# Feed-forward quantising of consecutive half tiles interleaved step by step, with two operand buffers and the rounding and transposes one unit later

**Trace summary.** How to read it: one execution, slowest core, us unless ns; L and a number is a source line. 1 busy time by engine, 2 the same in 40 slices (tenths; PEclk the granted TensorE clock), 3 DMA queues, 4 the chain that set the end, 5 groups by cost and what they waited for, 6 DMA issues and landing times.

```text
span 4368.4 us, 59116 instructions
## 1 busy us (share of the span) xinstructions
PE 3327.2 (76%) x21180; PEld 1750.2 (40%) x21180; DVE 2758.8 (63%) x6518; ACT 1538.8 (35%) x3108; POOL 1743.3 (40%) x2542
## 2 busy tenths in 40 slices
PE   5558887778768887688776887678886778778876
PEld 3323443444434444354343443344443344434324
DVE  6844584856749566584656747486583856749437
ACT  2214333333323433233333333333333333333342
POOL 2621262633526244361543515354262633526216
PEclk8779888898979988899888998889897899879987
DMA  1022101121020210202102111112101121020210
GB/s 61 1 61 65 37 3 37 35 66 37 3 71 1 66 37 3 71 3 64 37 9 66 39 40 27 38 34 66 37 3 37 35 66 37 3 70 1 72 23 10
DMA packets 96908, 160.62 MB, mean 37 GB/s; under 512 B 13904, under 2 KB 33232, under 8 KB 95568
## 3 DMA queue, kind: packets, MB, share of 16 engines
q1 hardware_dynamic: 94704, 155.76, 13.9%
q10 hardware_dynamic: 1888, 0.84, 0.1%
HBM read 81.05 MB, written 58.72 MB: 32 GB/s over the span
## 4 chain that ended last, share of the span: by engine, by line
PE 34%; DVE 27%; POOL 14%; issue 12%; ACT 6%; DMA 5%; SPq 1%; POOLq 0%; ACTq 0%; DVEq 0%; another core or an unknown queue 0%
DVE NM L1480 7%; POOL HQ L756 4%; PE PS L1003 3%; PE PS L814 3%; PE PS L849 3%; DMA BIG<-content_parts_d 3%; PE PS L850 3%; PE PS L1138 3%; PE PS L1076 2%; POOL SC L750 2%; PE PS L944 2%; DVE ST L1386 2%; PE PS L1135 2%; PE PS L878 2%; POOL SC L706 1%
## 5 line engine op out<-in xcount | busy, mean ns | idle before, releaser
L1214 ACT ACTIVATE BIG<-PS 128x512 f32<-128x512 f32 (+3 forms) x1536 | 703.8, 489 | 1014.5 <-PE PS L850 1011.8
L1480 DVE TENSOR_REDUCE NM<-PS 128x1 f32<-128x512 f32 (+3 forms) x1536 | 798.7, 546 | 120.0 <-PE PS L835 87.6
L832 PE MATMUL PS<-BIG 128*128 128x512 f16 (+3 forms) x1536 | 487.5, 351 | 314.8 <-DVE NM L1480 225.4
L849 PE MATMUL PS<-BIG 128*128 128x512 f16 (+3 forms) x1536 | 524.7, 348 | 112.3 <-ACT BIG L1214 40.0
L1003 PE MATMUL PS<-WGU_hi,SC 128*128 128x352 f16 x2048 | 491.7, 332 | 57.8 <-DVE SC L1587 42.5
L680 POOL TENSOR_SCALAR_AFFINE_SELECT BIG<-BIG 128x512 f32<-128x512 f32 x256 | 178.7, 698 | 872.4 <-ACT BIG L1214 872.0
L850 PE MATMUL PS<-QX,KX 128*128 128x512 f16 (+3 forms) x1536 | 520.7, 346 | 0.0
L706 POOL TENSOR_TENSOR SC<-SC 128x512 f32<-128x512 f32 x128 | 161.9, 1264 | 767.8 <-DVE SC L1648 767.8
L832 PEld LDWEIGHTS PS<-BIG 128*128 128x128 f16 x1536 | 150.7, 100 | 578.2 <-DVE NM L1480 430.9
L814 PE MATMUL PS<-BIG,VB 128*32 128x512 f32 (+3 forms) x3072 | 359.8, 544 | 20.3 <-POOL BIG L680 20.2
L750 POOL TENSOR_TENSOR SC<-SC 128x352 f16<-128x352 f32 x256 | 238.2, 930 | 335.8 <-DVE SC L1424 325.4
(11 more groups left out here) (213 smaller groups left out, 6020.7 us busy)
## 6 DMA issues: line engine op xcount, KB each, us to landing
BIG<-rope_parts_d SPq DMA_DIRECT2D x192, 256.0 KB, 3.9
rope_parts_d<-SC SPq DMA_DIRECT2D x128, 256.0 KB, 2.4
BIG<-content_parts_d SPq DMA_DIRECT2D x128, 128.0 KB, 5.4
XU<-n_L_attn_a_hidden_states SPq DMA_DIRECT2D x8, 1024.0 KB, 6.4
content_parts_d<-SC SPq DMA_DIRECT2D x64, 128.0 KB, 2.6
XV<-XU SPq DMA_DIRECT2D x8, 1024.0 KB, 5.4
out_y<-XV SPq DMA_DIRECT2D x8, 1024.0 KB, 4.5
content_parts_d<-CLQ SPq DMA_DIRECT2D x32, 128.0 KB, 2.6
```

The costliest lines, as they stand in the source:

```text
L832: last = mm(o[:, 0:w], q[:, s, qt * P:(qt + 1) * P], kk[:, s, k0:k1], start=True, stop=not diagonal)
L849: mm(o[:, 0:q1 - q0], kk[:, s, kt * P:(kt + 1) * P], q[:, s, q0:q1], start=True, stop=False)
L1214: ac.activation(PT[:, n % 2, s, 0:q1 - q0], ring(u, kind)[:, 0:q1 - q0], ACT.Exp, scale=SCALE_B).then_inc(e_done, 1)
L1480: ve.tensor_reduce(out, o[:, 0:k1 - k0], AX.X, ALU.max, negate=True).then_inc(m_done, 1)
```

**Timings so far.**

| what | value |
|---|---|
| time, median of 3 runs | 4375.03 us (4372.15 to 4386.27) |
| profiled execution | 4370.12 us, span 4368.4 us |
| busy TensorE (PE) | 3327.2 us, 76% |
| busy VectorE (DVE) | 2758.8 us, 63% |
| busy GpSimd (POOL) | 1743.3 us, 40% |
| busy ScalarE (ACT) | 1538.8 us, 35% |
| mean granted TensorE clock | 0.876 |
| chain that ended last | PE 34%, DVE 27%, POOL 14%, issue 12%, ACT 6%, DMA 5% |
| of it POOL HQ L756, POOL SC L750 | 4%, 2% |

**Task.**

```python
def fp4_quant_dequant(x):
    xb = x.reshape(shape[:-1] + (shape[-1] // BLOCK, BLOCK))      # BLOCK = 16
    scale = jnp.maximum(jnp.max(jnp.abs(xb), -1, keepdims=True) / 6.0, 1e-12)
    idx = jnp.searchsorted(_MID, jnp.abs(xb / scale))
    return (_GRID[idx] * jnp.sign(xb) * scale).reshape(shape)     # grid 0 .5 1 1.5 2 3 4 6
def fp4_linear(x, w): return quantised x @ quantised w.T
gate, y = fp4_linear(x, w_gate), fp4_linear(x, w_up)              # 256 -> 704
h = jax.nn.silu(gate) * y
return fp4_linear(h, w_down)                                      # 704 -> 256
```

**Patch.** The quantising steps of half tiles k and k+1 are issued interleaved on VectorE: every step has a planned time of its own (0.4 to 1.7 units after the start of the half, before 0.26 to 0.82), and all programs of a pass are merged by time. Each program waits for its own last step only. HB, H1 and H2 get a second set (a new tile HX), BMH and BMHT a third. The gating of half k waits for half k-1's product h and no longer for the end of its quantising; two halves back now free the buffers. GpSimd's rounding moves from 0.85 to 1.85 units, the transposes from 1.7 to 2.7, their copy from 1.8 to 2.8, the down product and the add by 1.0 as well; a pass is planned one unit longer. The memory set aside for dynamic DMA is given a size of 4096.

```diff
-GATE_AT, UP_AT, TANH_AT, HT_AT, HTC_AT = -0.75, -0.55, -0.42, 1.7, 1.8
-DOWN_AT, ADD_AT = {False: 2.05, True: 2.45}, {False: 2.6, True: 3.2}
+GATE_AT, UP_AT, TANH_AT, HPOOL_AT, HT_AT, HTC_AT = -0.75, -0.55, -0.42, 1.85, 2.7, 2.8
+DOWN_AT, ADD_AT = {False: 3.05, True: 3.45}, {False: 3.6, True: 4.2}
+STEPS_AT = (0.4, 0.6, 0.8, 1.1, 1.3, 1.5, 1.7)
...
-               (at[k] + 0.65, "hscale", k), (at[k] + 0.85, "hpool", k),
+               (at[k] + 0.65, "hscale", k), (at[k] + HPOOL_AT, "hpool", k),
...
-    return sorted(ev), t + 1.7
+    return sorted(ev), t + 2.7
...
+        HX = sb("HX", [P, 3, HH])
-        HB = SC[:, 4800:4800 + HH]
+        HB = [SC[:, 4800:4800 + HH], HX[:, 0, :]]
...
-            def quantise(src, t1, t2, bm, nb, floor, max_ready, number, done, t0, dt):
-                go, wait = chain[0].go, chain[0].wait
+            def quantise(src, t1, t2, bm, nb, floor, max_ready, number, done, times, room=lambda: None):
+                mine = [0]
+                def go(ins):
+                    chain[0].go(ins)
+                    mine[0] = chain[0].n
+                def wait():
+                    dve.wait_ge(vec_chain, mine[0])
...
+                def half(t, i):
+                    yield t0 + k * t
+                    dve.wait_ge(tanh_ready, i + 1)
+                    if i >= 1:
+                        dve.wait_ge(h_ready, i)
-                        if i >= 1:
-                            dve.wait_ge(hq_ready, i)
...
+                    yield t0 + k * (t + 0.2)
+                    if i >= 2:
+                        dve.wait_ge(hq_ready, i - 1)
...
+                    def room():
+                        if i >= 2:
+                            dve.wait_ge(h_rounded, i - 1)
+                    yield from quantise(HB[i % 2], H1[i % 2], H2[i % 2], BMH[:, i % 3, :, :], HH // BLK, 1,
+                                        hmax_ready, i + 1, hq_ready, [t0 + k * (t + at) for at in STEPS_AT], room)
...
+                        programs.append(half(t, i))
+                return side_by_side(*programs)
...
-    nc = bacc.Bacc("TRN2", target_bir_lowering=False, num_devices=1)
+    nc = bacc.Bacc("TRN2", target_bir_lowering=False, num_devices=1, dynamic_dma_scratch_size=4096)
```

More of the change, by code:

```diff
@@ L108 @@
 LAST_STRETCH = 0.8
-GATE_AT, UP_AT, TANH_AT, HT_AT, HTC_AT = -0.75, -0.55, -0.42, 1.7, 1.8
-DOWN_AT, ADD_AT = {False: 2.05, True: 2.45}, {False: 2.6, True: 3.2}
+GATE_AT, UP_AT, TANH_AT, HPOOL_AT, HT_AT, HTC_AT = -0.75, -0.55, -0.42, 1.85, 2.7, 2.8
+DOWN_AT, ADD_AT = {False: 3.05, True: 3.45}, {False: 3.6, True: 4.2}
+STEPS_AT = (0.4, 0.6, 0.8, 1.1, 1.3, 1.5, 1.7)
+PAIR_STEPS_AT = (0.0, 0.16, 0.24, 0.34, 0.54, 0.68, 0.8)
 DOWN_LENGTH = 0.1
@@ L231, in build @@
         BMX = sb("BMX", [P, 2, 4, 32])
-        BMH = sb("BMH", [P, 2, 4, HH // BLK])
+        BMH = sb("BMH", [P, 3, 4, HH // BLK])
         BMXT = sb("BMXT", [P, 2, 32], BF16)
-        BMHT = sb("BMHT", [P, 2, HH // BLK], BF16)
+        BMHT = sb("BMHT", [P, 3, HH // BLK], BF16)
+        HX = sb("HX", [P, 3, HH])
         FLOOR = sb("FLOOR", [P, 2])
@@ L277, in build @@
         HA = SC[:, 4448:4448 + HH]
-        HB = SC[:, 4800:4800 + HH]
-        H1 = SC[:, 5152:5152 + HH]
-        H2 = SC[:, 5504:5504 + HH]
+        HB = [SC[:, 4800:4800 + HH], HX[:, 0, :]]
+        H1 = [SC[:, 5152:5152 + HH], HX[:, 1, :]]
+        H2 = [SC[:, 5504:5504 + HH], HX[:, 2, :]]
         HV = SC[:, 5856:5856 + 176].bitcast(F16)
@@ L741, in ff @@
                         pool.wait_ge(hmax_ready, i + 1)
-                        if i >= 2:
-                            pool.wait_ge(hq_parts, 2 * i - 2)
-                        scale_parts(BMH[:, i % 2, :, :], BMHT[:, i % 2, :], hscale_ready, 3 * i)
+                        if i >= 3:
+                            pool.wait_ge(hq_parts, 2 * i - 4)
+                        scale_parts(BMH[:, i % 3, :, :], BMHT[:, i % 3, :], hscale_ready, 3 * i)
                     elif kind == "hpool":
@@ L749, in ff @@
                             pool.wait_ge(hq_parts, 2 * i)
-                        po.tensor_tensor(HV, H1, H2, ALU.subtract).then_inc(h_rounded, 1)
+                        po.tensor_tensor(HV, H1[i % 2], H2[i % 2], ALU.subtract).then_inc(h_rounded, 1)
                         pool.wait_ge(h_rounded, i + 1)
@@ L754, in ff @@
                         pool.wait_ge(hscale_ready, 3 * i + 3)
-                        for j, scale in enumerate((BMHT[:, i % 2, :], BMH[:, i % 2, 3, :])):
+                        for j, scale in enumerate((BMHT[:, i % 3, :], BMH[:, i % 3, 3, :])):
                             po.tensor_tensor(blocks(HQ[:, i % 2, j, 0:HH]), blocks(HV),
@@ L1396, in moments @@
                                         ALU.mult).then_inc(moments_ready, 1)
-            def quantise(src, t1, t2, bm, nb, floor, max_ready, number, done, t0, dt):
-                go, wait = chain[0].go, chain[0].wait
-                yield t0
+            def quantise(src, t1, t2, bm, nb, floor, max_ready, number, done, times, room=lambda: None):
[5 more added lines that the diff above has]
+                    dve.wait_ge(vec_chain, mine[0])
+                yield times[0]
                 ve.tensor_reduce(bm[:, 0, :], blocks(src), AX.X, ALU.max,
                                  apply_absolute_value=True).then_inc(max_ready, 1)
-                yield t0 + 0.16 * dt
+                yield times[1]
                 dve.wait_ge(max_ready, number)
@@ L1409, in quantise @@
                                            FLOOR[:, floor:floor + 1].broadcast_to([P, nb]), ALU.mult, ALU.max))
-                yield t0 + 0.24 * dt
+                yield times[2]
                 wait()
                 go(ve.reciprocal(bm[:, 2, :], bm[:, 2, :]))
-                yield t0 + 0.34 * dt
+                yield times[3]
                 wait()
+                room()
                 go(ve.tensor_tensor(blocks(t1), blocks(src), spread(bm[:, 2, :], nb), ALU.mult))
-                yield t0 + 0.54 * dt
+                yield times[4]
                 wait()
                 go(ve.tensor_scalar(t2.bitcast(I32), t1.bitcast(I32), EXPONENT, None, ALU.bitwise_and))
-                yield t0 + 0.68 * dt
+                yield times[5]
                 wait()
                 go(ve.tensor_scalar(t2, t2, 1.0, MAGIC, ALU.max, ALU.mult))
-                yield t0 + 0.8 * dt
+                yield times[6]
                 wait()
@@ L1452, in weights @@
                     yield from quantise(src, t1, t2, bm, nb, 0, w_max, 1 if nb == 11 * C // BLK else 2, vec_chain,
-                                        t0, 0.35 * WT_START)
+                                        [t0 + 0.35 * WT_START * at for at in PAIR_STEPS_AT])
                     chain[0].n += 1
@@ L1565, in ff_chains, with rows, pair @@
             def ff_chains(xb, tiles, first, alone, t0, k, before):
+                def rows(t):
+                    if xb is XV:
+                        yield t0 + k * t
+                        dve.wait_ge(o_added, NT)
+                    yield from moments(xb, t0 + k * t, 1.0 * k, X_UP)
+                def pair(t, i):
+                    cols = slice(512 * i, 512 * i + 512)
+                    yield t0 + k * t
+                    dve.wait_ge(xn_ready, 2 * i + 2)
+                    if i >= 1:
+                        dve.wait_ge(x_rounded, i)
+                    if i >= 2:
+                        dve.wait_ge(xq_parts, 2 * i - 2)
+                    yield from quantise(XNF[:, cols], Q1, Q2, BMX[:, i % 2, :, :], 32, 1, xmax_ready, i + 1, xq_ready,
+                                        [t0 + k * (t + 0.9 * at) for at in PAIR_STEPS_AT])
@@ new lines, in half @@
+                def half(t, i):
+                    yield t0 + k * t
+                    dve.wait_ge(tanh_ready, i + 1)
+                    if i >= 1:
+                        dve.wait_ge(h_ready, i)
+                    ve.scalar_tensor_tensor(HA, TH, 1.0, B5[:, 0:HH], ALU.add, ALU.mult).then_inc(gated, 1)
+                    yield t0 + k * (t + 0.2)
+                    dve.wait_ge(gated, i + 1)
+                    dve.wait_ge(up_psum, i + 1)
+                    if i >= 2:
+                        dve.wait_ge(hq_ready, i - 1)
+                    ve.scalar_tensor_tensor(HB[i % 2], HA, 0.5 * DOWN * DOWN * X_UP, B6[:, 0:HH], ALU.mult,
+                                            ALU.mult).then_inc(h_ready, 1)
+                    yield t0 + k * (t + STEPS_AT[0])
+                    dve.wait_ge(h_ready, i + 1)
+                    if i >= 3:
+                        dve.wait_ge(hq_parts, 2 * i - 4)
+                    def room():
+                        if i >= 2:
+                            dve.wait_ge(h_rounded, i - 1)
+                    yield from quantise(HB[i % 2], H1[i % 2], H2[i % 2], BMH[:, i % 3, :, :], HH // BLK, 1,
+                                        hmax_ready, i + 1, hq_ready, [t0 + k * (t + at) for at in STEPS_AT], room)
@@ L1566, in ff_chains @@
+                programs = []
```

(17 more changed lines are left out.)

**After the run.** The edit cost 2.7% of the run time.

| | before | after |
|---|---|---|
| time, median | 4374.26 us (4372.15 to 4386.27) | 4491.95 us (4490.22 to 4493.42) |
| profiled execution | 4370.12 us, span 4368.4 | 4493.42 us, span 4491.7 |
| ratio after to before | | 1.0272, 95% interval 1.0253 to 1.0291 |
| mean granted TensorE clock | 0.876 | 0.868 |

What follows compares the result with a forecast made beforehand. VectorE was taken to set the pace where full, elsewhere the path through GpSimd that stalls TensorE. From 4375 us, less 70 for waits and 10 for passes alone, plus 23 for pass ends: 4318 us, range 4225 to 4400.

Steps and rivals of the forecast that it cites:

- waits for HQ and for the gating product: TensorE's waits before the transposes, 51.6 us, and before next gate and up products, 42.5 us: some 70 us to go.
- VectorE keeps the same work: On VectorE, where it is full: the change neither adds nor removes a step, so it can give little there.
- the wait of the maxima's products: The maxima's products waiting for VectorE, 225.4 us: stays about as it is, served in the same planned order.
- the two passes alone: Feed-forward passes running without attention: finer dealing fills about 5 us of idle VectorE in each, 10 us in all.
- the end of each of 23 passes: A tail one unit longer at the end of every pass: 1 us each, 23 us added.
- The strongest way to the other side: Pass ends: unhidden tail costs 92 us against 80 gained, attention's maxima some 20 us later, about 4405 us; slower given 0.23.

**Why the prediction was wrong.**

**The main cause.** The change makes the kernel 2.7% slower because it moves GpSimd's rounding one unit later, onto work that it hinders. With the quantising steps left dense and everything from the rounding on one unit later the kernel took 4593.75 us, 4.9% over before; with only the rounding put back to its old place it took 4399.25 us, 0.4% over. So the rounding's place is worth 4.5% there. Dealing out (issuing the quantising steps of two half tiles interleaved), which the delay was made for, gives 2.2% of it back and no more. No run put the rounding back with the dealing out kept, so that it is the main cause in the changed kernel too is inferred from these neighbours. In steps, each a difference of two ratios to before: the buffers -0.3%, the late transposes and down products +0.7%, the late rounding +4.5%, dealing out -2.2%; the sum is the +2.7% that was measured. It closes by construction, and in another order the steps might have had other sizes.

**How the rounding costs time.** Two ways were seen. The first is shown for the delay without dealing out; in the changed kernel the second is the larger.

First, it falls on VectorE's quantising of the next half tile. The means of the four large steps (scaling, exponent mask, magic number, add; 352 columns, both sets of buffers averaged), and their sum, in us:

| kernel | scaling | mask | magic | add | sum |
|---|---|---|---|---|---|
| before | 0.62 | 0.37 | 0.35 | 0.53 | 1.87 |
| delay without dealing out | 0.69 | 0.53 | 0.68 | 0.77 | 2.66 |
| the same, rounding put back | 0.63 | 0.39 | 0.34 | 0.52 | 1.89 |
| after (delay and dealing out) | 0.81 | 0.46 | 0.40 | 0.54 | 2.21 |

Between the second and third row lie 0.77 us a half tile, 198 us for 256 half tiles, as large as the 194.5 us between these kernels' times. The two need not be the same microseconds, since TensorE's wait for the row pairs' products was also 148 us in the one and 110 in the other; how they share the 194.5 us was not separated. VectorE's busy time tells the same, 2948.4 us with the rounding late and 2776.2 with it back. In the kernel after the steps are longer by 0.34 us a half tile, but no VectorE time was lost in all: it is busy 2706.7 us against 2758.8 before, since there the records of instructions that follow each other overlap more (one of these steps with the instruction ahead by 0.07 to 0.08 us on the mean, before by 0.02 to 0.04). There the longer steps may have made a half tile's chain longer, which no run measured. The Trainium skill, page "SBUF — State Buffer", section "Who interferes with whom", says that a VectorE instruction with two inputs in SBUF contends with a GpSimd instruction that reads SBUF, that one in a two-port mode is blocked or blocks altogether, and that a reduction does not contend. By that rule the trace agrees: the two tensor-by-tensor steps and the two scalar steps grew, and the block maximum stayed at 516 ns in both kernels without dealing out.

Second, the delay exposes the row pairs (two tiles of rows whose rounding to the grid stands between the half tiles). TensorE waits for them 190.9 us in all, before 69.0. The late rounding is one part of it: the rounding of the half tile ahead of a row pair now stands on GpSimd directly before the pair's own. It isn't all. With the second buffers alone the wait is 68.8 us, with the late transposes and down products 109.9, with the late rounding as well 148.2, and with dealing out 190.9. So each of the three adds about 40 us. They differ in length: of 64 such waits 9 are over 3 us before, with the buffers alone and with the late transposes, 16 with the late rounding as well, and 35 with dealing out. The late transposes and down product of a half tile no longer stand ahead of the pair's transposes, whose own time stayed, and in the dealt order VectorE's ready steps stand behind a gating that needs TensorE. With only the row pairs' transposes and their copy planned 0.55 units later the kernel took 4420.93 us, ratio 1.0098 against 1.0272: moving them is worth 1.7 of the 2.7%. A stall also costs clock: after 4.18 us of idle TensorE at one row pair the granted clock was 0.50 for some 7 us, against 1.00 at the same place before.

**Point by point.**

- That some 70 of 94 us of waits for HQ and for the gating product would go: the direction was right, the size was not; they fell to 61.3 us, so 33 us went. The step that failed is the one behind it, that waits taken off these two places would not come up at another. I never asked what GpSimd has planned one unit later. It is the row pair's rounding and VectorE's next quantising: the wait at the row pairs grew by 122 us, and the sum had no term for either.
- That VectorE keeps the same work: it has the same instructions and is busy 52 us less in all, but four of them became longer, 1.87 to 2.21 us a half tile. I took their durations as constants, and they depend on what GpSimd does at the time: with the delay and no dealing out VectorE's busy time grew by 190 us.
- That the wait of the maxima's products stays: 225.4 and 196.2 us; it fell by 29 us, which I had not counted.
- That the two passes alone gain 5 us each: the first ended 2.3 us earlier, and the stretch that holds the last did not change. Of the 10 us forecast 2 came.
- That the end of each of 23 passes costs 1 us: in the first pass of 8 tiles beside attention it grew by 7.2 us. With the last half tile of each pass planned as before the change, the kernel took 4471.57 us (ratio 1.0209), 0.6% less; with the row pairs' transposes later as well 4416.8 us (1.009), no gain over these alone.
- The strongest way to the other side was a tail of a whole unit, 4405 us. A later end of the pass is a real but small part of the loss, so the direction was named there with the wrong cause, and the range, to 4400 us, ended below this case and more than 90 us below the measured time.

Where passes hold no row pair and don't end the phase, a gain of the kind forecast is there: the attention phase with such a pass of 5 tiles went from 125.6 to 122.9 us. What remains open is the 0.9 to 1.0% that is left when the row pairs' transposes are moved. In that kernel VectorE is busy 2726.5 us, still less than the 2758.8 before, so it isn't VectorE's time in total. TensorE still waits 113.9 us at the row pairs against 69.0, VectorE 99.4 us for the tanh against 65.2, and TensorE's products take 3349.8 us against 3327.2. No run told these apart.

**What to carry to other kernels.**

When a stage is moved later in a fixed order, list for every engine what it will then run beside and directly ahead of: a delay that hides one wait moves the work onto something else, and all consumers behind it, here the row pairs' transposes, have to move with it. Interleaving two chains on an engine that issues in order also ties the first chain's ready steps to the second chain's inputs. Instructions that grow beside another engine are booked as busy time and appear in no list of waits (2948.4 us of VectorE against 2758.8 with the same instructions, in the kernel with the delay alone), so compare mean durations by line and form, not waits alone. And compare the engine's busy time too: here it fell in the changed kernel while four of its steps grew.

**What the runs showed of the hardware.**

VectorE's operations on 352 float32 columns from SBUF to SBUF took 0.94, 0.82 and 0.99 us beside GpSimd's two-input operations, against means of 0.37, 0.35 and 0.53 us in the kernel before. GpSimd's three operations of a half tile slowed less: 2.52 us together before, 2.78 with the rounding on top of VectorE's steps, 2.53 with it back. TensorE's granted clock fell from 1.00 to 0.50 in a stall of 4.18 us, and the products behind the stall ran at the lower level: a pair of matmuls took 0.79 us against 0.46. I had not expected that GpSimd's rounding on top of VectorE's steps could be worth 4% of a kernel whose GpSimd is busy 40% of the time.
